# Last mixture stage of a hybrid block: front of the first three batches moved into the tail of the causal attention stage

### What is the reference?

```python
def _L1_attn_b_ref(x, Wq, Wk, Wv, Wo, bo):            # 16 heads, HD = 8
    scores = jnp.where(causal_mask, -1e6, einsum(Q, K) * scale)
    weights = softmax(scores)
    return einsum(weights, V).reshape(b, s, 128) @ Wo + bo

def _L1_ffn_ref(x, gate_w, gate_b, w1, b1, w2, b2):   # E, K = 8, 2
    gate = softmax(xf @ gate_w + gate_b)
    topv, topi = top_k(gate, K)
    topv = topv / topv.sum(-1, keepdims=True)
    combine = (one_hot(topi) * topv[..., None]).sum(1)
    # per expert: out += (relu(xf @ w1e + b1e) @ w2e + b2e) * combine[:, e]

x = x + _L1_attn_b_ref(_layernorm(x), ...)
x = x + _L1_ffn_ref(_layernorm(x), ...)
```

### Which lines change?

The front's three long functions now return their steps instead of running them, so that they can be called from the causal stage. For stage 7, the steps of batches 0 to 2 are issued at the end of stage 6, before and around the last batch's output projection; batch 3 follows in stage 7, one step after the other without pipelining. POOL writes the front's constants ahead of the last batch's attention product and scatters batches 0 to 2 right behind it. The last output projection always uses the third job bank. Waits are added so that banks are free. `EARLY_STAGES` holds only 7; the same code paths for stage 5 are not active.

```diff
+EARLY_STAGES = (7,)
+        EARLY = 3
+        early = [p for p in layers if p in EARLY_STAGES and p - 1 in phases]
 def moe_pe(pe, p):
-            moe_front_pe(pe, p)
+            center, variance, logits, ranks = moe_front_pe(pe, p)
+            if p in early:
+                for c in range(EARLY, NB):
+                    center(c); variance(c); logits(c); ranks(c)
+            else:                       # the pipelined loop as before
...
 def moe_act(act, p):
+            if p in early:
+                for c in range(EARLY, NB):
+                    square(c); roots(c); high_rows(c); weight(c)
...
 def moe_dve(dve, own, p):
+            if p in early:
+                scaled(3)
+                place(2)
+                route(3)
+                place(3)
...
+            table()
 def moe_pool(pool, own, p):
+            if p in early:
+                moe_scatter(pool, p, range(EARLY, NB))
+            else:
+                pool.wait_ge(x_done, at[p])
+                moe_pool_consts(pool, own, p)
+                moe_scatter(pool, p, range(NB))
...
+        def out_bank(b, k):
+            return JOB_BANKS[2] if b == NB - 1 else JOB_BANKS[k % 3]
 def causal_pe(pe, p):
-            project_out(NB - 1)
+            if 7 in early:
+                center, variance, logits, ranks = moe_front_pe(pe, 7)
+                pe.wait_ge(c_exp_done, 2 * CU)
+                pe.wait_ge(c_job_read, sum(k[0] != "out" for k in job_kind))
+                pe.wait_ge(x_done, at[p] + NB - 1)
+                center(0)
+                center(1)
+                variance(0)
+                pe.wait_ge(c_u_done, NG)
+                center(2)
+                variance(1)
+                logits(0)
+                variance(2)
+                logits(1)
+                logits(2)
+                project_out(NB - 1)
+                ranks(0)
+                ranks(1)
+                ranks(2)
 def causal_act(act, p):
             unnormalised(NG - 1)
-            reciprocal(NB - 1)
+            if 7 in early:
+                square, roots, high_rows, weight = moe_front_act(act, 7)
+                square(0)
+                square(1)
+                roots(0)
+                square(2)
+                roots(1)
+                roots(2)
+                high_rows(0)
+                high_rows(1)
+                reciprocal(NB - 1)
+                weight(0)
+                high_rows(2)
+                weight(1)
+                weight(2)
 def causal_pool(pool, own, p):
+            if 7 in early:
+                pool.wait_ge(c_pv_done, CU)
+                moe_pool_consts(pool, own, 7)
             attended(NB - 1)
+            if 7 in early:
+                moe_scatter(pool, 7, range(EARLY))
 def causal_dve(dve, own, p):
-            residual(NB - 1)
+            if 7 in early:
+                constants, scaled, route, place, table = moe_front_dve(dve, own, 7)
+                dve.wait_ge(c_pv_done, CU)
+                constants()
+                scaled(0)
+                scaled(1)
+                route(0)
+                scaled(2)
+                place(0)
+                residual(NB - 1)
+                route(1)
+                place(1)
+                route(2)
```

More of the change, by code:

```diff
@@ L613, in split_qkv_dve, with front_banks @@
                                            op0=ALU.mult, op1=ALU.subtract).then_inc(a_split, 1)
+        EARLY = 3
+        early = [p for p in layers if p in EARLY_STAGES and p - 1 in phases]
+        def front_banks(p, c):
+            return ((6, 7), (2, 3), (6, 7), (3, 5))[c] if p == 5 and p in early else (c, 4 + c)
         def both_first(p, c):
@@ L629, in center @@
                     pe.wait_ge(x_done, at[p] - NB + c + 1)
-                nc.tensor.matmul(P[:, c, :], center_w[:, :], x[:, c, :], start=True, stop=True).then_inc(xc_ready, 1)
+                if p == 5 and p in early and c == 2:
+                    pe.wait_ge(s_row_l, 2 * (NB * q + 1))
+                    pe.wait_ge(s_pos_ready, NB * q + 1)
+                nc.tensor.matmul(P[:, front_banks(p, c)[0], :], center_w[:, :], x[:, c, :], start=True, stop=True)\
+                  .then_inc(xc_ready, 1)
             def variance(c):
-                if c == 0:
+                if c == 0 and p not in early:
                     pe.wait_ge(x_done, at[p])
                 pe.wait_ge(sq_ready, NB * k + c + 1)
-                nc.tensor.matmul(P[:, 4 + c, :], mean_w[:, :], sq[:, c, :], start=True, stop=True)\
+                nc.tensor.matmul(P[:, front_banks(p, c)[1], :], mean_w[:, :], sq[:, c, :], start=True, stop=True)\
                   .then_inc(var_ready, 1)
@@ L643, in logits @@
                 for t in range(T):
-                    ins = nc.tensor.matmul(P[:, 4 + c, t * E:(t + 1) * E], src[:, c, 128 * t:128 * t + 128],
+                    ins = nc.tensor.matmul(P[:, front_banks(p, c)[1], t * E:(t + 1) * E], src[:, c, 128 * t:128 * t + 128],
                                            router[:, :], start=True, stop=True)
@@ L647, in logits @@
                 for t in range(T):
-                    ins = nc.tensor.matmul(P[:, c, 128 * t:128 * t + 128], src[:, c, 128 * t:128 * t + 128],
+                    ins = nc.tensor.matmul(P[:, front_banks(p, c)[0], 128 * t:128 * t + 128], src[:, c, 128 * t:128 * t + 128],
                                            ident[:, :], start=True, stop=True)
@@ L654, in ranks @@
                 sel, incl = (a[:, c, :, :].rearrange("p e t -> p (e t)") for a in (s_sel, s_incl))
-                nc.tensor.matmul(P[:, 4 + c, 64:96], k_tri, sel, start=True, stop=False)
-                ins = nc.tensor.matmul(P[:, 4 + c, 64:96], k_ones, incl, start=False, stop=True)
+                nc.tensor.matmul(P[:, front_banks(p, c)[1], 64:96], k_tri, sel, start=True, stop=False)
+                ins = nc.tensor.matmul(P[:, front_banks(p, c)[1], 64:96], k_ones, incl, start=False, stop=True)
                 if c == NB - 1:
-                    ins = nc.tensor.matmul(P[:, 4 + c, 96:104], k_ones, s_incl[:, c, :, T - 1], start=True, stop=True)
+                    ins = nc.tensor.matmul(P[:, front_banks(p, c)[1], 96:104], k_ones, s_incl[:, c, :, T - 1], start=True, stop=True)
                 ins.then_inc(s_rank_ready, 1)
[L661 to L669, removed]
+            return center, variance, logits, ranks
         def moe_front_act(act, p):
@@ L678, in square @@
                 act.wait_ge(xc_ready, NB * k + c + 1)
-                nc.scalar.activation(sq[:, c, :], P[:, c, :], ACT.Square).then_inc(sq_ready, 1)
+                nc.scalar.activation(sq[:, c, :], P[:, front_banks(p, c)[0], :], ACT.Square).then_inc(sq_ready, 1)
             def roots(c):
@@ L684, in roots @@
                 for dst, done, scale, eps in jobs:
-                    nc.scalar.activation(dst[:, c, :], P[:, 4 + c, :], ACT.Ln, scale=scale, bias=const(eps))\
+                    nc.scalar.activation(dst[:, c, :], P[:, front_banks(p, c)[1], :], ACT.Ln, scale=scale, bias=const(eps))\
                       .then_inc(ln_ready, 1)
@@ L695, in high_rows @@
                 nc.scalar.activation(rows_h[:, T * c:T * c + T, :, 0:D],
-                                     P[:, c, :].rearrange("p (t d) -> p t d", t=T).unsqueeze(2)
+                                     P[:, front_banks(p, c)[0], :].rearrange("p (t d) -> p t d", t=T).unsqueeze(2)
                                      .broadcast_to([128, T, 2, D]), ACT.Copy, scale=Y_SCALE).then_inc(s_row_h, 1)
@@ L702, in weight @@
                   .then_inc(s_exp_ready, 1)
[L704 to L712, removed]
+            return square, roots, high_rows, weight
         def moe_front_dve(dve, own, p):
@@ L717, in moe_front_dve, with constants @@
             k, singles, boths, lns = norm_of[p]
-            own.link(nc.vector.tensor_scalar(k_tri, masks[:, 0, :], -1.0, -1.0, ALU.is_ge, ALU.mult))
-            own.link(nc.vector.memset(k_ones, 1.0))
+            def constants():
+                own.link(nc.vector.tensor_scalar(k_tri, masks[:, 0, :], -1.0, -1.0, ALU.is_ge, ALU.mult))
+                own.link(nc.vector.memset(k_ones, 1.0))
             def scaled(c):
@@ L723, in scaled @@
                     dve.wait_ge(rstd2_ready, NB * boths + c + 1)
-                    nc.vector.scalar_tensor_tensor(out=y[:, c, :], in0=P[:, c, :], scalar=col("rms_w"),
+                    nc.vector.scalar_tensor_tensor(out=y[:, c, :], in0=P[:, front_banks(p, c)[0], :], scalar=col("rms_w"),
                                                    in1=rstd2[:, c, :], op0=ALU.mult, op1=ALU.mult)\
@@ L727, in scaled @@
                 dve.wait_ge(rstd_ready, NB * singles + c + 1)
-                nc.vector.tensor_tensor(xn[:, c, :], P[:, c, :], rstd[:, c, :], ALU.mult).then_inc(xn_ready, 1)
+                nc.vector.tensor_tensor(xn[:, c, :], P[:, front_banks(p, c)[0], :], rstd[:, c, :], ALU.mult).then_inc(xn_ready, 1)
             def route(c):
@@ L736, in route @@
                 dve.wait_ge(s_logits_ready, NB * q + c + 1)
```

(109 more changed lines are left out.)

### What does the profiler show before the change?

One profiled execution on the slowest core, in us unless ns is written; L12 is line 12 of the kernel. 1 busy time (PEld: TensorE's weight loads), 2 busy tenths in 40 slices (PEclk: granted clock), 3 DMA queues, 4 the chain that ended last, 5 costly groups with the idle time before them and its releaser, 6 DMA issues.

```text
span 1744.0 us, 26514 instructions
## 1 busy us (share of the span) xinstructions
PE 1318.8 (76%) x8624; PEld 657.0 (38%) x8624; DVE 999.5 (57%) x1920; ACT 882.3 (51%) x1609; POOL 874.3 (50%) x735
## 2 busy tenths in 40 slices
PE   4666640996999999999844974961978999964496
PEld 1211220884223223232223862431864233213386
DVE  5899973673654655546172747362545777527153
ACT  6666630554665665656432534431855356432383
POOL 4777737461665765657344736025661133214574
PEclk8899865998999999999866987975999899656698
DMA  9999711229999600000032220002230011110223
GB/s 255 142 99 144 1 48 49 77 61 179 119 114 131 2 1 1 1 1 1 0 122 62 76 79 0 0 14 60 72 95 2 16 37 37 29 30 23 62 80 101
DMA packets 237533, 105.65 MB, mean 61 GB/s; under 512 B 107618, under 2 KB 229090, under 8 KB 236388
## 3 DMA queue, kind: packets, MB, share of 16 engines
q1 hardware_dynamic: 227428, 83.45, 35.2%
q0 software_dynamic: 9984, 20.60, 3.5%
HBM read 35.79 MB, written 68.21 MB: 60 GB/s over the span
## 4 chain that ended last, share of the span: by engine, by line
PE 60%; POOL 11%; DVE 11%; issue 10%; ACT 4%; DMA 3%; SPq 1%; POOLq 0%; ACTq 0%; DVEq 0%
PE P L480 13%; PE P L1255 7%; POOL s_slots L1047 6%; PE P L1239 5%; POOL WK L365 4%; PE P L1781 3%; PE P L896 3%; PE P L1214 2%; DVE WK L1911 2%; PE P L917 2%; PE P L895 2%; PE P L1741 2%; PE P L897 2%; PE P L1270 2%; PE P L1742 2%
## 5 line engine op out<-in xcount | busy, mean ns | idle before, releaser
L1053 POOL DMA_INDIRECT s_outs<-WK x184 | 212.0, 1152 | 151.2 <-ACT WK L969 115.6
L1391 POOL TENSOR_TENSOR WK<-WK 128x1024 f32<-128x1024 f32 x96 | 226.2, 2356 | 58.3 <-ACT WK L1340 57.8
L1431 DVE TENSOR_REDUCE y<-P 128x2 f16<-128x1024 f32 x128 | 157.6, 1231 | 150.7 <-PE P L1214 150.7
L1047 POOL DMA_INDIRECT s_slots<-WK x128 | 125.1, 978 | 113.0 <-DVE WK L788 76.2
L480 PE MATMUL P<-WK,w_hl 128*128 128x256 f16 (+1 forms) x1380 | 175.6, 282 | 3.3 <-issue 1.5
L1340 ACT ACTIVATE WK<-P 128x512 f32<-128x512 f32 x256 | 138.9, 595 | 50.6 <-PE P L1242 50.6
L365 POOL TENSOR_TENSOR WK<-WK 128x512 f32<-128x512 f32 x64 | 129.6, 2027 | 53.3 <-DVE WK L407 53.3
L852 PE MATMUL P<-ident_h,WK 128*128 128x128 f16 x368 | 38.2, 230 | 142.3 <-DMA WK<-s_slots 140.7
L480 PEld LDWEIGHTS P<-WK,w_hl 128*128 (+1 forms) x1380 | 134.1, 106 | 30.5 <-issue 12.7
L1911 DVE CUSTOM_DVE_ANT_0 WK<-P,WK 128x128 bf16<-128x128 f32 (+3 forms) x256 | 112.1, 488 | 55.7 <-PE P L1742 54.8
L1890 POOL TENSOR_SCALAR_AFFINE_SELECT WK<-WK 128x256 f32<-128x256 f32 x128 | 51.8, 406 | 181.9 <-ACT WK L1837 178.5
(11 more groups left out here) (266 smaller groups left out, 2792.0 us busy)
## 6 DMA issues: line engine op xcount, KB each, us to landing
s_slots<-blank SPq DMA_DIRECT2D x4, 10270.0 KB, 79.3
WK<-s_slots SPq DMA_DIRECT2D x92, 130.0 KB, 2.2
WK<-s_outs SPq DMA_DIRECT2D x32, 256.0 KB, 5.0
c_bounce<-raw SPq DMA_DIRECT2D x16, 256.0 KB, 2.0
s_outs<-WK POOLq DMA_INDIRECT x184
s_slots<-WK POOLq DMA_INDIRECT x128, 2.3
raw<-in_f_up SPq DMA_DIRECT2D x1, 2048.0 KB, 8.2
raw<-in_f_down SPq DMA_DIRECT2D x1, 2048.0 KB, 11.9
```

Source lines behind the costliest of these rows:

```text
L1047: nc.gpsimd.indirect_dma_start(s_slots[q], bass.IndirectOffsetOnAxis(ap=s_pos[:, t, i:i + 1], axis=0), rows_u[:, t, i, :], None).then_inc( ...
L1053: nc.gpsimd.indirect_dma_start(s_outs, bass.IndirectOffsetOnAxis(ap=blk_u[:, slot, t, TOK_SLOT:TOK_SLOT + 1], axis=0), s_o[:, ring, t, :], ...
L1391: nc.gpsimd.tensor_tensor(a_sum[:, g % 2, :, :], first, a_pt[:, m % PBUF, :, :], ALU.add)\
L1431: nc.vector.tensor_reduce(out=a_nm[:, g % 2, t, 0:65:64], in_=P[:, 0:2, :], op=ALU.max, axis=AX.X, negate=True).then_inc(a_max_done, 1)
```

### How fast was the old version?

| what | value |
|---|---|
| time, median of 3 runs | 1742.2 us (1739.7 to 1745.75) |
| profiled execution's own time | 1745.71 us |
| its span | 1744.0 us |
| mean granted PE clock | 0.858 of full speed |
| PE busy | 1318.8 us (76%) |
| DVE busy | 999.5 us (57%) |
| ACT busy | 882.3 us (51%) |
| POOL busy | 874.3 us (50%) |
| POOL scatter into s_slots (L1047), all four mixture stages | 128 transfers, 125.1 us busy, 978 ns each |

### What did the forecast say?

It took POOL's queue of 32 scatters as the bound: a start 16.2 us earlier, less a delay of 0 to 2.5 us and a gap of 0 to 2 us, gains 12 to 16 us; forecast 1727.5 us, range 1723 to 1733 us.

### What happened to the run time?

Change in run time: -1.1%.

The changed kernel took 1724.58 us (1713.8 to 1728.81, 4 runs) against 1742.85 us before (1739.7 to 1745.75, 4 runs). The ratio is 0.9886, with a 95% interval of 0.9837 to 0.9935: faster by about 20 us, between 11 and 28 us. In 11 more runs against 34 of the kernel before the ratio was 0.9904, 0.9870 to 0.9938: 16.7 us of 1738.4 us, between 11 and 23 us. The ratios leave out one launch of the kernel before (1751.2 us) and one of a later experiment (1741.97 us), each over 1.5% above the fastest launch of its own kernel. The profiled execution took 1723.23 us, its span was 1721.5 us, and its mean granted clock was 0.865.

A forecast was written before the change was run, and what follows sets the result against it.

The forecast's parts named there:

- POOL's queue of 32 scatters: Last stage: POOL's first scatter sets the end, with 32 scatters of 1.26 us each following without a gap.
- norm and logits of three batches fit into the wait for the attention's transfers: End of stage 6: this work goes into idle time of 14.5 us on PE and 10.6 us on ACT.
- ranks and placing of batch 0 follow the projection and cost 2.9 us: After the last output projection: two steps remain before POOL's first scatter, 2.9 us as before.
- A delay of 0 to 2.5 us by the reciprocal: Last output projection: the reciprocal waits behind batch 1's high rows, ending about 1570.6 against 1568.10 us; 0 to 2.5 us.
- A gap of 0 to 2 us before batch 2's scatters: POOL's queue after 16 scatters: batch 2's placing waits behind batch 3's unpipelined norm; a possible gap of 0 to 2 us.
- POOL's run at its old length: POOL's scatters in the last stage: 40.3 us for 32, 1.26 us each, without a gap.
- an undelayed start 16.2 us earlier: POOL's first scatter: at 1575.8 us instead of 1591.98 us if the projection is not delayed, 16.2 us earlier.
- The feared other side, batch 3 starving POOL: Stage 7: batch 3's serial chain feeds POOL late, gaps and delayed projection eat all 16 us; about 1748 us, slower 0.02.

### Why was the prediction right on the mechanism and too small on the size?

**Main cause, shown.** The change made the kernel faster by 17 us (16.7 us by 11 launches against 33, 17.2 us in the trace) because POOL's queue of 32 scatters into device memory sets when the experts of the last stage can start, and the change lets it begin 16.5 us earlier: 19.0 us behind the last read of the attention sums (ACT's last copy of them out of PSUM), against 35.5 us. The queue runs for some 40 us, about 1.26 us a scatter, and in six profiles the span ended 111.4 to 111.9 us behind the start of the last scatter, wherever that lay. Holding only the scatters back by 6.7 us, with the front as early as in the change, made the end 7.1 us later in the trace; the gain in time fell from 16.7 to 9.0 us, with intervals (11 to 23 and 2 to 16 us) that overlap. The front itself does not set the end: the table of blocks was ready 15.3 us before the last scatter in that run.

**That norm and logits of three batches fit into the wait for the attention's transfers: right.** PE and ACT stood idle there 14.5 and 10.6 us. Norm and logits of three batches went in, and the output projection still ended 16.4 us behind the last read, against 16.5 us before.

**That ranks and placing of batch 0 follow the projection and cost 2.9 us: right.** The first scatter began 2.6 us behind it.

**A delay of 0 to 2.5 us by the reciprocal, which stands behind the high rows: mis-sized; it was zero.** The prediction took 13.6 us from the first centering to the second high rows out of the old trace and let it begin 0.6 us behind the last read. After the change it took 11.3 us and began 0.15 us ahead of the read, and ACT still waited 0.44 us for a transfer when it was done. The old figure was not fit for the new place, for two reasons in the rows. The old front began with PE at a granted clock of 0.50 (1.2 GHz), as PE had idled 14.5 us and only projected since: its first two centerings took 3.62 us. The new one begins at a granted clock of 1.00 (2.4 GHz), straight behind the attention's matmuls: 1.98 us, which is 1.6 of the 2.3 us. And batch 3's steps no longer stand between those of the first batches. The idle time is what lowers the clock: before, PE was granted 0.98 in the 2 us around the last read and 0.50 from 5 us behind it on. With the front taken back into its old place the clock was 1.00 there, and behind 14.5 us of idle time the first two centerings again took 3.62 us. That two-level clock is what the Trainium skill describes ("TensorE: Matmul & The Clock Gate", Part 1: The HAM clock gate): half rate by default and after idling, full rate once busy. The trace agrees on the idle time; it also shows PE at 0.50 over the 30 us ahead of the read, before as after, with short matmuls and waits between them.

**A gap of 0 to 2 us before batch 2's scatters: mis-sized; there was none.** DVE finished batch 2's last rows 0.5 us before POOL took up that batch, and POOL's idle time there was the usual 0.30 us. So the estimate that both come at the same time was close, and with a margin this thin it is partly luck that no gap opened. With only batch 0 early, POOL did run dry: it stood 6.2 us and the trace kept 8.8 us of the 17.2.

**A term that was left out: 0.9 us.** The prediction kept POOL's run at its old length, 40.3 us from the first to the last scatter at "1.26 us each"; but 31 steps of 1.26 us are 39.1 us. The rest is mostly one scatter that took 2.01 us instead of 0.96. After the change the 32 took 39.4 us, with none above 1.08 us. This is timing, and it came with the change. DVE computes a wide product (128x736, 1.40 us) for the table of blocks; a scatter that began 0.17 us behind its start took 2.01 us, while after the change, in both profiles, a scatter had begun 0.20 us ahead of it and took 1.00 us. In the runs with the front taken back, with POOL held and with only batch 0 early, a scatter began 0.40 to 0.42 us behind that start and took 1.77 or 1.78 us. Nothing in the change aims at this, so these 0.9 us are luck.

**The sum.** The prediction put an undelayed start 16.2 us earlier and its forecast at 14.7 us, so it took off 1.5 us for two delays of 0 to 4.5 us together, without saying how it chose 1.5. The trace gave a start 16.5 us earlier and an end 17.2 us earlier. The 2.5 us between 14.7 and 17.2 are the 1.5 us for delays that did not come, 0.3 us of the start, and 0.9 us of the long scatter, less 0.2 us behind the last scatter.

**The range.** 1723 to 1733 us was built on a single median of three runs and the terms above, and left out how far launches of the same program differ. The stage's own gain of 17.2 us, taken from the 1742.2 us that the prediction started from, gives 1725.0 us, inside the range. The measured ratio of the first comparison gives 1722.3 us, just outside; its interval spans 1714 to 1731 us. So the mis-sized delays moved the time to the lower end of the range, and the last 2.7 us are not told apart from scatter between launches. The kernel before alone ran from 1722.6 to 1748.4 us in 33 launches, and its time fell as the launch's mean granted clock rose, 0.878 in the fastest and 0.857 in the slowest (correlation -0.96). With the front taken back into its old place, the instruction that reads the last sums fell at 1543 us instead of 1556 us. So 5.3 us of the 22.5 us between the spans of the first two profiles are not the change's.

**The feared other side, batch 3 starving POOL: did not come.** Its rows were done 4.4 us before POOL wanted them.

### What carries over to other kernels?

When one in-order queue with a fixed cost for each transfer sets the end of a stage, find what its first transfer needs and pull that forward, with enough of the next work that the queue never runs dry: with only one batch early a gap of 5.9 us in the middle cost as much as a start that is 5.9 us late. Look also at what another engine does beside the queue: a wide DVE product made one transfer 0.8 to 1.05 us longer. For moved work, don't take durations from the old place: check which clock PE is granted there and what else stood in the queues. And before a range of a few us is given, find out how far launches differ: read the stage from an instruction just ahead of the change, and let the range cover both the stage and the scatter.

### What did the runs show of the hardware that was not expected?

The launches differ most in PE's clock during the causal attention, where its matmuls come in short groups with waits between them. Over 1437 to 1540 us the six profiles were granted 0.74 to 0.97; in none of the five stretches ahead of it did they differ by more than 0.06. In the stretch from 1480 to 1540 us, all of it ahead of the change, PE was granted 0.60 before and 0.94 with no early stage (columns: stretch, its length, busy time and count of PE, PEld, DVE, ACT and POOL, granted clock, DMA share, GB/s). First the kernel before:

```profile
1480.00:1540.00 60.00, 58.57 (x313) 14.19 (x314) 32.72 (x136) 26.54 (x39) 14.57 (x34) 0.60 0.12 32
```

and the changed program with no early stage:

```profile
1480.00:1540.00 60.00, 53.06 (x400) 16.00 (x396) 37.84 (x155) 35.65 (x52) 20.31 (x46) 0.94 0.15 39
```

As the second launch was 13 us ahead by then, the two lines hold different parts of the stage. At the same place, from 76.6 to 16.6 us ahead of the last read of the sums, it is 0.60 with 312 matmuls before and 0.97 with 431 with no early stage, while PE's busy time barely tells the two apart, 58.6 and 56.0 us. Both orders of work showed both levels: at this place the changed kernel had 0.60 in one profile and 0.94 in the other. What decides it in a launch stays open; no run here varied it.

An indirect scatter of 128 rows cost POOL 0.96 us, at times up to 1.10 us, and 0.30 us of issue while PE, ACT and DVE worked on the front. DVE's wide product made it longer: in the last stage and in the mixture stage near 1180 us, over six profiles, the ten scatters that began 0.17 to 0.42 us behind the product's start took 1.77 to 2.01 us, and ended 2.2 us behind that start. In the other two cases, both of the changed kernel's last stage, a scatter began 0.20 us ahead of the product and took 1.00 us. No run moved the product on purpose, and why it holds the scatter up is not shown.

The last scatter landed 2.31 us after it was begun. By the Trainium skill ("DMA: Bandwidth & Descriptors", Anatomy of one DMA — SWDGE (gpsimd) path), a transfer from this queue has a fixed cost of about 2.0 us, most of it until the write is confirmed. The 2.31 us here are near that; the traces do not show how they divide.
